# Attention sums by pairs of key tiles in the last group of heads, and the projected tiles' residuals step by step

### What does this kernel compute?

```python
attn = einsum('bqc,bkc->bqk', qf * scale, kf)          # + relative positions
attn = softmax(attn, axis=-1)                          # exp / sum over 1024 keys
o    = attn @ vf                                       # + q
x    = x + (o @ w_proj.T + b_proj)                     # projection, residual
t    = x; t = t + moe_ffn(layer_norm(t))               # router, common expert, chosen expert
```

### What does the change do?

In the last group alone, VectorE adds the exponentials of the two key tiles of each step into pair_sum (a ring of 5), and one sums call for each pair M, on the added tiles, takes the place of two. The order of the calls by quarter becomes values, sums, values, none. ScalarE reuses a slot of prob_T when the values and the addition have read it. The projection starts one step later (22 instead of 21), and VectorE adds each projected tile to x at that tile's own step, not all four at the last.

```diff
@@ -51,7 +51,9 @@
 QKV_AT, CENTER_AT = (0, 2, 5), (3, 8, 19)
 EARLY_AT = (23, 25)
 QT_AT, REL_AT, K_HI_AT, REL_HI_AT, MAX_AT = 6, (6, 7), 11, 12, 14
-PROJ_AT, TOKENS_AT = 21, 31
+PROJ_AT, TOKENS_AT = 22, 31
+PAIR_SUMS = 5
+LAST_AT = STEPS * (NG - 1)
 CONV_CUT = 4
 ROOT_STEPS = 3
 GAIN_AT, ROOT_AT = (3, 8), (22, 24)
@@ -213,6 +215,8 @@
         shift_v = sa("shift_v", [P, 1])
         o_raw = sa("o_raw", [P, HALF])
         den = sa("den", [P, HALF])
+
+        pair_sum = sa("pair_sum", [P, PAIR_SUMS, HALF])
 
         start = ExitStack()
         prob_T = sb("prob_T", [P, PROBS, 2, HALF], F32, start)
@@ -327,6 +331,7 @@
         scores_full, probs_ready, pv_done, out_read = sem("scores_full"), sem("probs_ready"), sem("pv_done"), sem("out_read")
         sums_done, den_read = sem("sums_done"), sem("den_read")
         heads_done = sem("heads_done")
+        pair_added = sem("pair_added")
 
         t_normed = sem("t_normed")
         x2_hi, x2_lo = sem("x2_hi"), sem("x2_lo")
@@ -915,6 +920,17 @@
                 if j == 1:
                     mm.then_inc(sums_done, 1)
 
+            def pair_sums(M):
+
+                if M % KP == 0:
+                    pe.wait_ge(den_read, M // KP)
+                for r in range(GH):
+                    n = GH * M + r - LAST_AT
+                    pe.wait_ge(pair_added, n + 1)
+                    mm = nc.tensor.matmul(DEN[r * HD:(r + 1) * HD, :], ones32[:, :], pair_sum[:, n % PAIR_SUMS, :],
+                                          start=(M % KP == 0), stop=(M % KP == KP - 1), skip_group_check=True)
+                mm.then_inc(sums_done, 1)
+
             def project(t):
 
                 if t % HT == 0:
@@ -960,8 +976,12 @@
                             mm = nc.tensor.transpose(bank[:, j * P:(j + 1) * P], w_raw[:, j, c * P:(c + 1) * P], ident[:, :])
                         mm.then_inc(full, 1)
                     M, quarter = divmod(STEPS * g + n, GH)
-                    if M:
+                    if M and GH * (M - 1) < LAST_AT:
                         (values, sums)[quarter // 2](M - 1, quarter % 2)
+                    elif M and quarter == 1:
+                        pair_sums(M - 1)
+                    elif M and quarter % 2 == 0:
+                        values(M - 1, quarter // 2)
                     if g < NG - 1:
                         maxima(g + 1, n, 1)
                     elif PROJ_AT <= n < PROJ_AT + HT:
@@ -971,8 +991,7 @@
                         router(0)
             for j in range(2):
                 values(2 * KP * NG - 1, j)
-            for j in range(2):
-                sums(2 * KP * NG - 1, j)
+            pair_sums(2 * KP * NG - 1)
 
 
             def ranks():
@@ -1294,7 +1313,11 @@
                     N = STEPS * g + n
                     if N >= PROBS:
 
-                        act.wait_ge(sums_done, (N - PROBS) // GH + 1)
+                        if N - PROBS < LAST_AT:
+                            act.wait_ge(sums_done, (N - PROBS) // GH + 1)
+                        else:
+                            act.wait_ge(pv_done, (N - PROBS) // GH + 1)
+                            act.wait_ge(pair_added, N - PROBS - LAST_AT + 1)
                     for j in range(2):
                         u = 2 * N + j
                         act.wait_ge(scores_full, u + 1)
@@ -1533,15 +1556,19 @@
             def over_experts(a, tiles_=NT):
                 return a.unsqueeze(1).to_broadcast([P, tiles_, E])
 
+            def add_projected(t):
+                if t == 0:
+                    dve.wait_ge(bias_added, 1)
+                b, n = at(("proj", t, 0, 0))
+                dve.wait_ge(aux_full[b], n + 1)
+                nc.vector.tensor_tensor(x[:, t, :], AUX[b][:, 0:D], x[:, t, :], ALU.add).then_inc(aux_done[b], 1)
+
             def residual(h):
 
                 ts = range(h * HT, (h + 1) * HT)
-                if h == 0:
-                    dve.wait_ge(bias_added, 1)
-                for t in ts:
-                    b, n = at(("proj", t, 0, 0))
-                    dve.wait_ge(aux_full[b], n + 1)
-                    nc.vector.tensor_tensor(x[:, t, :], AUX[b][:, 0:D], x[:, t, :], ALU.add).then_inc(aux_done[b], 1)
+                if h:
+                    for t in ts:
+                        add_projected(t)
                 for t in ts:
                     b, n = at(("proj", t, 0, 0))
                     dve.wait_ge(aux_done[b], n + 1)
@@ -1574,7 +1601,18 @@
                                                over_experts(b_router[:, :], HT), ALU.add)
 
 
+            def add_pair(n):
+
+                N = LAST_AT + n
+                dve.wait_ge(probs_ready, 2 * N + 2)
+                if n >= PAIR_SUMS:
+
+                    dve.wait_ge(sums_done, (N - PAIR_SUMS) // GH + 1)
+                nc.vector.tensor_tensor(pair_sum[:, n % PAIR_SUMS, :], prob_T[:, N % PROBS, 0, :], prob_T[:, N % PROBS, 1, :],
+                                        ALU.add).then_inc(pair_added, 1)
+
             for n in range(STEPS):
+                add_pair(n)
                 i, at_ = divmod(n, HALF_STEPS)
                 if OUT_LAST_AT <= at_ < OUT_LAST_AT + 4:
                     epilogue(2 * NG - 3 + i, at_ - OUT_LAST_AT)
@@ -1585,6 +1623,8 @@
                 if n in WEIGHTS_AT[3:]:
                     split_w2(0, 0, WEIGHTS_AT.index(n) - 3)
 
+                if PROJ_AT <= n < PROJ_AT + HT:
+                    add_projected(n - PROJ_AT)
                 if n == PROJ_AT + HT - 1:
                     residual(0)
                 if n == TOKENS_AT - 1:
```

### Where does the old version spend its time?

How to read it: one execution, slowest core, us unless ns; L and a number is a source line. 1 busy time by engine, 2 the same in 40 slices (tenths; PEclk the granted TensorE clock), 3 DMA queues, 4 the chain that set the end, 5 groups by cost and what they waited for, 6 DMA issues and landing times. The chain is left out here.

```text
span 839.0 us, 11283 instructions
## 1 busy us (share of the span) xinstructions
PE 717.5 (86%) x4144; PEld 396.4 (47%) x4144; DVE 539.6 (64%) x768; ACT 359.9 (43%) x647; POOL 98.5 (12%) x107
## 2 busy tenths in 40 slices
PE   4680679895999886889989898999979999999995
PEld 3360132441333351322223445645868787888872
DVE  4578989949868769897254176445244646556484
ACT  3356013564534465434675324032235646455460
POOL 2514020110020101050101000210000000000004
PEclk9876597997999987999999799999989999999998
DMA  4016411046006036306900000290298999999945
GB/s 117 15 39 147 99 35 38 0 129 128 1 1 101 0 110 106 115 1 101 363 14 1 1 9 1 76 355 3 76 368 296 383 342 375 352 360 358 371 146 159
DMA packets 111457, 119.42 MB, mean 142 GB/s; under 512 B 59245, under 2 KB 103801, under 8 KB 111417
## 3 DMA queue, kind: packets, MB, share of 16 engines
q1 hardware_dynamic: 109401, 112.80, 43.0%
q0 software_dynamic: 2016, 6.10, 2.1%
HBM read 92.43 MB, written 13.86 MB: 127 GB/s over the span
## 5 line engine op out<-in xcount | busy, mean ns | idle before, releaser
L1301 ACT ACTIVATE prob_T<-S 128x512 f32<-128x512 f32 x192 | 104.6, 598 | 126.6 <-PE S L884 126.4
L1523 DVE SCALAR_TENSOR_TENSOR w_lo<-stage,w_hi 128x1536 f16<-128x1536 f32 x48 | 84.2, 1754 | 93.0 <-ACT w_hi L1273 93.0
L1499 DVE TENSOR_REDUCE row_max<-AUX 128x1 f32<-128x512 f32 x192 | 121.1, 683 | 23.8 <-PE AUX L866 23.4
L884 PE MATMUL S<-stack_q,stack_k 128*128 128x512 f16 x384 | 106.0, 400 | 12.2 <-ACT prob_T L1301 12.2
L866 PE MATMUL AUX<-stack_k,stack_q 128*128 128x512 f16 x192 | 73.9, 440 | 48.3 <-issue 25.9
L1273 ACT ACTIVATE w_hi<-stage 128x1536 f16<-128x1536 f32 x48 | 71.6, 1491 | 101.3 <-DMA stage<-in_L_ffn_W 97.5
L1414 DVE SCALAR_TENSOR_TENSOR conv<-image,taps,conv 128x1024 f32<-128x1024 f32 x72 | 98.6, 1370 | 15.3 <-ACT conv L1189 13.1
L884 PEld LDWEIGHTS S<-stack_q,stack_k 128*128 128x128 f16 x384 | 34.2, 101 | 92.6 <-ACT prob_T L1301 38.7
L1071 PE MATMUL S<-sx_T,w 128*128 128x128 f32 x576 | 69.0, 283 | 6.4 <-ACT sx_T L1346 6.3
L866 PEld LDWEIGHTS AUX<-stack_k,stack_q 128*128 128x128 f16 x192 | 17.7, 100 | 117.2 <-issue 55.9
L1071 PEld LDWEIGHTS S<-sx_T,w 128*128 128x128 f32 x576 | 67.6, 198 | 8.8 <-ACT sx_T L1346 8.7
(11 more groups left out here) (234 smaller groups left out, 1002.6 us busy)
## 6 DMA issues: line engine op xcount, KB each, us to landing
w<-in_L_ffn_W SPq DMA_DIRECT2D x48, 768.0 KB, 6.7
stage<-in_L_ffn_W SPq DMA_DIRECT2D x48, 768.0 KB, 10.8
rel_rows<-rel_or_w SPq DMA_DIRECT2D x12, 392.0 KB, 2.5
rel_or_w<-rel_rows SPq DMA_DIRECT2D x24, 128.0 KB, 3.1
b_s<-in_L_ffn_b SPq DMA_DIRECT2D x16, 192.0 KB, 9.1
slot_in<-bp_row SPq DMA_DIRECT2D x15, 192.0 KB, 6.6
normed_or_o<-slot_in SPq DMA_DIRECT2D x15, 192.0 KB, 9.9
slot_out<-normed_or_o POOLq DMA_DIRECT2D x14, 192.0 KB, 5.7
```

The costliest lines, as they stand in the source:

```text
L884: mm = nc.tensor.matmul(S[:, u % SB, :], k[:, r, t * P:(t + 1) * P], q[:, r, h * HALF:(h + 1) * HALF], start=(k is not stack_k2), stop=(k ...
L1301: nc.scalar.activation(prob_T[:, N % PROBS, j, :], S[:, u % SB, :], ACT.Exp).then_inc(probs_ready, 1)
L1499: nc.vector.tensor_reduce(row_max[:, r, t, h:h + 1], AUX[b][:, :], AX.X, ALU.max).then_inc(aux_done[b], 1)
L1523: nc.vector.scalar_tensor_tensor(to, src, W_SCALE, high, ALU.mult, ALU.subtract).then_inc(signal, 1)
```

### How long did it take before?

| what | us |
|---|---|
| time, median of 3 runs | 835.25 (834.56 to 835.88) |
| the profiled execution: its time, and the span of its profile | 840.75, 839.0 |
| busy in the span: TensorE / VectorE / ScalarE | 717.5 / 539.6 / 359.9 |
| a plain step of the last group (score calls at 404.31, 406.28, 408.25) | 1.97 |
| VectorE, one low half of a weight third (page, L1523) | 1.754 |
| ScalarE, one high half of a weight third (page, L1273) | 1.491 |
| last group, first scores to the last call of sums | 395.5 to 483.9 |

### What happened to the run time?

The kernel needs nearly the same time, 0.4% less.

| | before | after |
|---|---|---|
| median (range), 22 runs each | 837.52 us (834.56 to 841.39) | 834.40 us (830.52 to 839.47) |
| ratio, 95% interval | | 0.996 (0.9946 to 0.9974) |
| span of the profiled execution | 839.0 us | 836.6 us |

0.40% of 837.52 us is 3.35 us (2.2 to 4.5 us by the interval); the medians differ by 3.12 us. The traces show where the gain comes from: one stretch, from the first scores of the last group to the first matmul of the common expert. It takes 90.38 us before (393.51 to 483.89; the table ahead of the prediction begins it at 395.5, which is step 1) and 87.05 us after (393.60 to 480.65), 3.33 us less.

What follows compares the result with a forecast made beforehand. TensorE was taken to set the pace in the last group's plain steps. Savings of 6.3 us and 1.6 us at the tail, gross 7.9 us, less losses of 4.8 us, gave net 3.1 us: 832.2 us, range 828.5 to 836.0.

Steps and rivals of the forecast that it cites:

- The tail: At the tail one of two sums calls goes, about half of the 16 matmuls from 480.6 to 483.9 us: 1.6 us.
- TensorE sets the pace of a plain step and a call less saves about 0.9 us: Last group: seven steps (7 to 31) lose a 1.07 us call, ScalarE then bounds them at about 1.1 us; 6.3 us together.
- A loss of about 1.3 us around step 17, where ScalarE holds the scores back: Around step 17: the values' copy waits for a call one step later; ScalarE, already late from three weight halves, delays scores: 1.3 us.
- About 0.8 us lost at the projection: Projection: three or four additions between the epilogue's parts (2.4 us), against a projection one step later (2.0 us): about 0.8 us lost.
- About 1.3 us lost at step 29 and 1.4 us before the token transposes: Step 29's sums need additions behind residual statistics and weight halves: 1.3 us; step 31's tokens follow step 30's addition: 1.4 us.
- The gain reaches the end whole: After the last sums everything waits in one chain for tokens, router and weights, so the gain, about 3.1 us, arrives whole.
- The addition itself: VectorE takes 32 additions of about 0.69 us, 22 us, with idle time for most of them, but works in order.

### Why was the prediction right in its size, and which step failed?

The prediction was a gain of 3.1 us, to 832.2 us from 835.25. Measured were 3.35 us by the ratio (0.40%, between 0.26% and 0.54%) and 3.12 us by the medians, from a median before of 837.52 us; 834.4 us lies in the range.

**The main cause.** The change is two changes: sums halved by additions on VectorE, and the projection one step later with each projected tile's residual at its own step (the later projection, below). Two savings were nearly paid away by one cost. Kernels with parts of the change, in microseconds of their traces from the first scores of the last group to the first matmul of the common expert (the stretch):

| kernel | to the router's first matmul | router | last values and sums (tail) | stretch |
|---|---|---|---|---|
| before | 79.29 | 5.19 | 5.90 | 90.38 |
| later projection alone | 77.35 | 3.63 | 5.99 | 86.97 |
| later projection, additions read by no one | 79.37 | 5.19 | 5.82 | 90.38 |
| later projection, halved sums without additions | 73.00 | 5.19 | 4.78 | 82.97 |
| the change, two traces | 78.34, 78.36 | 4.64, 4.59 | 4.07, 4.13 | 87.05, 87.08 |
| the change, the epilogue's parts in one piece | 74.85 | 4.49 | 4.23 | 83.57 |

Up to the router the later projection saves 1.94 us, because the work of one more step fills TensorE's wait for VectorE's epilogue (2.39 to 0.43 us); the halved sums save 4.35 us; and the additions cost 5.34 us, with which that wait is back, at 2.97 us. That leaves 0.95 us. The tail gives 1.83 us, as one call of sums is gone there, and the router 0.55 us.

The later projection alone gains as much, 0.53% (0.35% to 0.71%) against 0.40%, and the two intervals overlap. In its trace this rests in part on a router of 3.63 us: without the router's time, the stretch falls by 1.85 us with the later projection alone and by 0.93 us more with the whole change. All rows but those of the change are single traces.

**TensorE sets the pace of a plain step and a call less saves about 0.9 us.** Right, a little low. The two steps with nothing beside them (7 and 11) gave 1.05 and 1.02 us. The tail gave 1.83 us where 1.6 were forecast, but the forecast halved a time read too long: it began at 480.6 us, where a weight load stands, and the sums' own row begins at 481.40 and takes 2.49 us to the common expert, of which half is 1.25. The sums took 0.96 us after, 1.53 less, as about half of that time before was at half the clock and none after; the other 0.30 us came in the values ahead of them, where the clock rose earlier.

**A loss of about 1.3 us around step 17, where ScalarE holds the scores back.** Right in kind, and larger: steps 15 and 19 were to save 1.8 us and kept 0.12. ScalarE, with the high halves of the weights and a copy that now waits one step longer, let TensorE wait three times, 1.9 us in all with the one at step 28; without the additions these waits stayed the same, so VectorE's additions are not their cause.

**About 0.8 us lost at the projection.** This step failed: the place cost about 2 us. It set VectorE's additions between the epilogue's parts (2.4 us) against a projection one step later (2.0 us), and left out TensorE's clock. The wait grew from 2.39 to 2.97 us, and behind it the granted clock fell to 0.50, in both traces of the changed kernel. From step 21 to step 26 TensorE lost 1.08 us although step 23 was to save 0.9. Of this the longer wait is 0.6 us. By the rows at the two levels the clock cost about 1.7 us: the first projection took 2.87 us to the next scores and not 2.04, and those scores with their projection 3.66 us where the kernel without additions took 2.80, 0.8 and 0.9 us more. With the epilogue's parts in one piece ahead of the additions the wait was 1.17 us, the clock stayed up, and the time fell by 1.08% (0.76% to 1.41%) against before, in place of 0.40%. So the additions in the way at that one place are most of the price, 3.5 of the 5.3 us up to the router.

**About 1.3 us lost at step 29 and 1.4 us before the token transposes.** Right in kind and too high: the sums of step 29 took 0.6 us longer, less than half of the forecast, and TensorE waited 1.15 us for the tokens.

**The gain reaches the end whole.** As far as the time can tell, right: 3.33 us in the stretch, 3.1 to 3.35 us in the time. The work behind the stretch took 355.1 us before and 356.0 and 353.1 us in the two traces of the change, so single traces settle it no closer.

**What the prediction did not see.** The residuals step by step are what makes the later projection pay. With the projection at step 22 and the residuals still together the kernel took 0.66% more than before: the fourth projection waited 3.44 us for a bank, held until a weight half on VectorE was done. And 0.55 us of the gain came from the router, of whose matmuls fewer ran at the half clock; that term was in no sum, and why its clock falls where it does stays open. So the closeness of the net, 3.1 to 3.35, is in part luck: the losses at the projection (1.2 us) and around step 17 (0.4 us) were forecast too small, and the losses at step 29 and before the transposes too large, with a router (0.55 us) and a tail (0.2 us) that made up for the rest.

The addition itself was priced well from a row of the same shape: 0.69 us forecast and measured. The page "VectorE: DVE Perf Modes" of the Trainium skill (the section on the TRN2 errata) gives (N + 151) / 0.96 ns for an fp32 tensor_tensor addition, 691 ns for 512 elements. The trace agrees, at 0.69 us. Three in a row, behind the epilogue in one piece, took 1.89 us.

### What carries over to other kernels?

Work moved to an engine with idle time costs what it delays in that engine's order, not its busy time: 32 additions of 0.69 us, 22 us of busy time, cost 5.3 us up to the router, 3.5 of them because three stood between the parts of one epilogue that TensorE waited for. When a change has two halves, cross them (neither, each, both) before crediting the one that the name speaks of, and look in each for a row that varies by itself, as the router did by up to 1.6 us. And a longer wait of TensorE can cost twice, as itself and as clock.

### What did the runs show of the hardware that was not expected?

TensorE's granted clock, by the length of the wait ahead of its next work in the projections:

| wait, us | clock behind it | kernel |
|---|---|---|
| 0.43, 1.05, 1.17 | 1.00 | later projection and its residuals alone; halved sums without additions; epilogue in one piece |
| 2.24, 2.39 | 1.00 | additions read by no one; before |
| 2.97, 2.97 | 0.50 | the change, two traces |
| 3.44 | 0.50 | projection at 22, residuals together |

The wait of 2.97 us was followed by a fall in both executions traced, and with 0.6 us more of waiting than before came 1.7 us more at the half clock. The others are single executions, and no threshold follows from them.

The router follows a wait of 3.3 to 3.5 us in every kernel, and its clock falls too, but not at the same point: it took 5.19 us before, with the additions read by no one and with the halved sums without additions, 5.15 with the projection at 22 and the residuals together, 4.64 and 4.59 in the two traces of the change, 4.49 with the epilogue in one piece and 3.63 with the later projection and its residuals alone. What sets that point was not found; it is worth up to 1.6 us.
